# GpSimd steps held until a named VectorE step, and three groups of filler matmuls taken out

**Profile.** How to read it: one execution, slowest core, us unless ns; L and a number is a source line. 1 busy time by engine, 2 the same in 40 slices (tenths; PEclk the granted TensorE clock), 3 DMA queues, 4 the chain that set the end, 5 groups by cost and what they waited for, 6 DMA issues and landing times.

```text
span 169.1 us, 4534 instructions
## 1 busy us (share of the span) xinstructions
PE 152.1 (90%) x1941; PEld 128.0 (76%) x1948; DVE 123.7 (73%) x228; ACT 100.3 (59%) x152; POOL 84.6 (50%) x92
## 2 busy tenths in 40 slices
PE   7999999999088899999999999967899999999991
PEld 2777677887066665789989899846678899999991
DVE  1375878999939979999588999966570667654764
ACT  3139999996601574965955416644885362984730
POOL 5235059229992177303389400697794213248541
PEclk9999999999759999999999999999999999999998
DMA  5999930150000000001200022000010002000101
GB/s 142 363 394 420 356 97 4 48 209 4 0 0 4 0 4 0 0 4 62 93 31 4 6 87 100 0 4 4 6 62 4 0 0 66 0 0 4 62 0 62
DMA packets 8155, 11.43 MB, mean 68 GB/s; under 512 B 1092, under 2 KB 7108, under 8 KB 7752
## 3 DMA queue, kind: packets, MB, share of 16 engines
q1 hardware_dynamic: 7576, 11.08, 18.5%
q10 hardware_dynamic: 560, 0.07, 0.3%
HBM read 8.52 MB, written 1.06 MB: 57 GB/s over the span
## 4 chain that ended last, share of the span: by engine, by line
PE 68%; DVE 22%; issue 4%; ACT 4%; DVEq 0%; ACTq 0%
PE PS L1582 13%; PE PS L1600 7%; PE PS L1468 7%; PE PS L1495 5%; PE PS L1398 5%; PE PS L1552 4%; DVE nparts L958 3%; PE PS L1572 3%; PE PS L1525 3%; DVE half L1059 3%; PE PS L1505 3%; DVE wmag L1071 2%; PE PS L1476 2%; PE PS L1446 2%; PE PS L1560 2%
## 5 line engine op out<-in xcount | busy, mean ns | idle before, releaser
L958 DVE TENSOR_REDUCE nparts<-PS 128x6 f32<-128x768 f32 x32 | 29.1, 949 | 9.6 <-PE PS L1505 9.6
L1582 PE MATMUL PS<-h2p,wguT 128*128 128x256 f32 x240 | 30.8, 286 | 0.0
L1582 PEld LDWEIGHTS PS<-h2p,wguT 128*128 128x128 f32 x240 | 29.4, 191 | 0.4 <-DVE h2p L1001 0.2
L577 ACT ACTIVATE probs<-PS 128x768 f32<-128x768 f32 x32 | 23.9, 812 | 9.7 <-PE PS L1535 8.7
L343 POOL TENSOR_SCALAR_AFFINE_SELECT probs<-probs 128x1024 f32<-128x1024 f32 x12 | 13.7, 1143 | 12.0 <-ACT probs L577 11.9
L364 POOL TENSOR_TENSOR hsq<-hsq 128x512 f32<-128x512 f32 x11 | 14.2, 1295 | 7.6 <-ACT hsq L607 7.2
L1398 PE MATMUL PS<-warm 128*128 128x512 bf16 x21 | 8.5, 523 | 9.0 <-DVE nparts L958 7.7
L1468 PE MATMUL PS<-hT,wqk 128*128 128x256 f32 x64 | 15.2, 384 | 0.1
L593 ACT ACTIVATE sg<-PS 128x512 f32<-128x512 f32 x15 | 8.8, 592 | 10.1 <-PE PS L1582 9.8
L348 POOL TENSOR_TENSOR wg<-wpr,gate 128x512 f32<-128x512 f32 x4 | 7.9, 1990 | 12.7 <-PE PS L1572 6.6
L1005 DVE TENSOR_TENSOR hb<-sg,PS 128x512 f32<-128x512 f32 x15 | 10.2, 684 | 5.6 <-ACT sg L593 5.4
(11 more groups left out here) (147 smaller groups left out, 352.9 us busy)
## 6 DMA issues: line engine op xcount, KB each, us to landing
wraw<-in_w_gate_up SPq DMA_DIRECT2D x2, 1024.0 KB, 10.6
xs<-in_x SPq DMA_DIRECT2D x4, 256.0 KB, 6.1
wmod_sb<-in_wmod SPq DMA_DIRECT2D x1, 1024.0 KB, 10.3
wraw<-in_w_down SPq DMA_DIRECT2D x1, 1024.0 KB, 15.3
gate<-gates SPq DMA_DIRECT2D x1, 1024.0 KB, 4.6
k_stack<-k_stack SPq DMA_DIRECT2D x8, 128.0 KB, 2.1
out_x<-ob SPq DMA_DIRECT2D x8, 128.0 KB, 1.8
wmod_sb<-in_wmod SPq DMA_DIRECT2D x2, 256.0 KB, 3.9
```

The source lines that it names most:

```text
L577: return nc.scalar.activation(probs[:, u, 2 * h:2 * h + 2, :], two_banks(at)[:, :, 0:HW], ACT.Exp, scale=SCALE)
L958: return nc.vector.tensor_reduce(nparts[b % 2][:, u, 2 * h:2 * h + 2, 0:3], two_banks(at)[:, :, 0:HW].rearrange("p a (k n) -> p a k n", n= ...
L1582: last = mm(bank(at + g)[:, i * T:(i + 1) * T], wguT[:, n % CT, col:col + P], h2p[:, n // CT, n % CT, :], start=(n == 0), stop=(n == 2 * C ...
```

**Starting point.**

| | us |
|---|---|
| median of 3 runs | 169.44 |
| the profiled execution's own time | 170.82 |
| its span | 169.1 |
| TensorE busy | 152.1 (90%) |
| VectorE busy | 123.7 (73%) |
| ScalarE busy | 100.3 (59%) |
| GpSimd busy | 84.6 (50%) |
| mean granted TensorE clock | 0.975 |

**Task.**

```python
mod = (silu(c) @ wmod).reshape(4, 6, 1, 256)
sa, ca, ga, sb, cb, gb = (mod[:, i] for i in range(6))
ga = (2 * (ga >= 0) - 1) * maximum(abs(ga), 0.25)      # gb likewise
h = layernorm(x) * (1 + ca) + sa
x = x + ga * (causal_attention(h @ w_attn + b_attn) @ w_proj + b_proj)
h = layernorm(x) * (1 + cb) + sb
# per group of 64 weights, bf16: scale = mean|w|; w_hat = clip(round(w/scale), -1, 1) * scale
gate, up = split(h @ (w + (w_hat - w)).T)
hid = silu(gate) * up
x = x + gb * (rms_norm(hid) @ ternary(w_proj_ffn).T)
```

**Change tried.** Eighteen waits are added to GpSimd's list, each on a step of VectorE: the GpSimd step after it may not start before that VectorE step has ended. Two of them stand in the place of `wpr_in` and of `hidden_done`, and `proj_bias_done` is dropped there. Three calls of `keep_warm` (3, 4 and 2 matmuls) are taken out of TensorE's list, and waits that the new ones imply are dropped from TensorE and VectorE. No step computes anything else than before.

```diff
--- before.py
+++ after.py
@@ -388,19 +388,21 @@
             pool.wait_ge(moments1_done, 4)
             inverse_deviation1(3).then_inc(inverse_deviation1_done, 1)
             pool.wait_ge(gate_rows_out_done, 1)
+            pool.wait_ge(weight_signs_done, 1)
             gates().then_inc(gates_done, 1)
             pool.wait_ge(gate_in, 16)
-            pool.wait_ge(wpr_in, 16)
+            pool.wait_ge(scaled_done, 2)
             gated_proj(0).then_inc(gated_proj_done, 1)
             gated_proj(1).then_inc(gated_proj_done, 1)
-            pool.wait_ge(proj_bias_done, 1)
             biased_x(0).then_inc(biased_x_done, 1)
             biased_x(1).then_inc(biased_x_done, 1)
             pool.wait_ge(normalized1_done, 3)
             biased_x(2).then_inc(biased_x_done, 1)
             pool.wait_ge(normalized1_done, 4)
+            pool.wait_ge(ternary_done, 2)
             biased_x(3).then_inc(biased_x_done, 1)
             pool.wait_ge(exps_done, 10)
+            pool.wait_ge(less_weights_done, 2)
             causal(1, 0).then_inc(causal_done, 1)
             pool.wait_ge(exps_done, 12)
             causal(1, 1).then_inc(causal_done, 1)
@@ -410,14 +412,18 @@
             causal(1, 3).then_inc(causal_done, 1)
             pool.wait_ge(moments2_done, 1)
             inverse_deviation2(0).then_inc(inverse_deviation2_done, 1)
+            pool.wait_ge(above_half_done, 3)
             gated_proj(2).then_inc(gated_proj_done, 1)
             pool.wait_ge(project_out_done, 2)
+            pool.wait_ge(less_weights_done, 3)
             gated_proj(3).then_inc(gated_proj_done, 1)
             pool.wait_ge(moments2_done, 2)
+            pool.wait_ge(plus_weights_done, 3)
             inverse_deviation2(1).then_inc(inverse_deviation2_done, 1)
             pool.wait_ge(hidden_done, 1)
             squares(0, 0).then_inc(squares_pool, 1)
             pool.wait_ge(hidden_high_done, 2)
+            pool.wait_ge(hidden_low_dve, 1)
             hidden_low(nc.gpsimd, 0, 1).then_inc(hidden_low_pool, 1)
             pool.wait_ge(hidden_high_done, 3)
             hidden_low(nc.gpsimd, 0, 2).then_inc(hidden_low_pool, 1)
@@ -436,6 +442,7 @@
             pool.wait_ge(add_squares_done, 3)
             halve_squares(0).then_inc(halve_squares_done, 1)
             pool.wait_ge(hidden_high_done, 7)
+            pool.wait_ge(hidden_low_dve, 3)
             hidden_low(nc.gpsimd, 1, 2).then_inc(hidden_low_pool, 1)
             pool.wait_ge(square_sums_done, 1)
             squares(1, 1).then_inc(squares_pool, 1)
@@ -460,6 +467,7 @@
             pool.wait_ge(exps_done, 24)
             causal(2, 3).then_inc(causal_done, 1)
             pool.wait_ge(hidden_high_done, 8)
+            pool.wait_ge(output_done, 2)
             hidden_low(nc.gpsimd, 1, 3).then_inc(hidden_low_pool, 1)
             pool.wait_ge(exps_done, 26)
             causal(3, 0).then_inc(causal_done, 1)
@@ -476,17 +484,21 @@
             pool.wait_ge(mean_squares_done, 2)
             inverse_rms(1).then_inc(inverse_rms_done, 1)
             pool.wait_ge(moments2_done, 4)
+            pool.wait_ge(output_done, 4)
             inverse_deviation2(3).then_inc(inverse_deviation2_done, 1)
             pool.wait_ge(hidden_done, 9)
             squares(2, 0).then_inc(squares_pool, 1)
             pool.wait_ge(squares_act, 4)
             pool.wait_ge(squares_pool, 6)
+            pool.wait_ge(hidden_low_dve, 5)
             add_squares(2, 1).then_inc(add_squares_done, 1)
             pool.wait_ge(squares_act, 5)
             pool.wait_ge(add_squares_done, 7)
+            pool.wait_ge(h2_low_done, 4)
             add_squares(2, 2).then_inc(add_squares_done, 1)
             pool.wait_ge(squares_act, 6)
             pool.wait_ge(add_squares_done, 8)
+            pool.wait_ge(hidden_low_dve, 7)
             add_squares(2, 3).then_inc(add_squares_done, 1)
             pool.wait_ge(add_squares_done, 9)
             halve_squares(2).then_inc(halve_squares_done, 1)
@@ -495,13 +507,16 @@
             pool.wait_ge(mean_squares_done, 3)
             inverse_rms(2).then_inc(inverse_rms_done, 1)
             pool.wait_ge(squares_act, 8)
+            pool.wait_ge(output_done, 6)
             add_squares(3, 1).then_inc(add_squares_done, 1)
             pool.wait_ge(squares_act, 9)
             pool.wait_ge(add_squares_done, 10)
+            pool.wait_ge(hidden_low_dve, 8)
             add_squares(3, 2).then_inc(add_squares_done, 1)
-            pool.wait_ge(hidden_done, 16)
+            pool.wait_ge(hidden_low_dve, 10)
             squares(3, 3).then_inc(squares_pool, 1)
             pool.wait_ge(mean_squares_done, 4)
+            pool.wait_ge(hidden_low_dve, 11)
             inverse_rms(3).then_inc(inverse_rms_done, 1)
 
         @block.scalar
@@ -1185,7 +1200,6 @@
             dve.wait_ge(scales_out_dve, 6)
             dve.wait_ge(scales_out_act, 6)
             least_scales(2).then_inc(least_scales_done, 1)
-            dve.wait_ge(less_weights_done, 2)
             plus_weights(1).then_inc(plus_weights_done, 1)
             dve.wait_ge(least_scales_done, 3)
             above_half(2).then_inc(above_half_done, 1)
@@ -1733,7 +1747,6 @@
             scores_by_query(1, 1, 0, 6).then_inc(scores_by_query_done, 1)
             pe.wait_ge(maxima_done, 11)
             pe.wait_ge(exps_done, 7)
-            keep_warm(3, 0)
             scores_by_query(1, 2, 0, 2).then_inc(scores_by_query_done, 1)
             pe.wait_ge(exps_done, 8)
             pe.wait_ge(maxima_done, 12)
@@ -1859,17 +1872,15 @@
             pe.wait_ge(maxima_done, 28)
             pe.wait_ge(values_out_dve, 1)
             scores_by_query(3, 2, 4, 6).then_inc(scores_by_query_done, 1)
+            pe.wait_ge(stacked[3][1][1], 32)
             pe.wait_ge(exps_done, 17)
             pe.wait_ge(maxima_done, 29)
-            keep_warm(4, 0)
-            pe.wait_ge(stacked[3][1][1], 32)
             scores_by_query(3, 3, 0, 4).then_inc(scores_by_query_done, 1)
             pe.wait_ge(exps_done, 18)
             pe.wait_ge(maxima_done, 30)
             scores_by_key(2, 1, 2, 6).then_inc(scores_by_key_done, 1)
             pe.wait_ge(maxima_done, 31)
             pe.wait_ge(exps_done, 19)
-            keep_warm(2, 0)
             scores_by_key(2, 2, 0, 2).then_inc(scores_by_key_done, 1)
             pe.wait_ge(maxima_done, 32)
             pe.wait_ge(exps_done, 20)
@@ -1900,7 +1911,6 @@
             weigh_values(3, 0, 2).then_inc(weigh_values_done, 1)
             pe.wait_ge(divided_done, 6)
             turn_y(2, 3).then_inc(turn_y_done, 1)
-            pe.wait_ge(hidden_low_dve, 2)
             pe.wait_ge(exps_done, 31)
             down(1, 0, 0).then_inc(down_done, 1)
             pe.wait_ge(y_out_act, 2)
@@ -1909,7 +1919,6 @@
             pe.wait_ge(causal_done, 12)
             pe.wait_ge(weighed_out_act, 4)
             weigh_values(3, 1, 2).then_inc(weigh_values_done, 1)
-            pe.wait_ge(hidden_low_dve, 3)
             down(1, 1, 0).then_inc(down_done, 1)
             pe.wait_ge(weighed_out_act, 5)
             pe.wait_ge(residual_done, 3)
@@ -1971,7 +1980,6 @@
             pe.wait_ge(squares_pool, 7)
             pe.wait_ge(square_sums_done, 4)
             tile_square_sums(3, 0, 0).then_inc(tile_square_sums_done, 1)
-            pe.wait_ge(hidden_low_dve, 10)
             down_tile(3, 6).then_inc(down_tile_done, 1)
             pe.wait_ge(squares_act, 10)
             pe.wait_ge(tile_square_sums_done, 1)
```

**Effect.** Change in run time: -4.1%.

The changed kernel took 163.17 us (median of 4 runs, 161.95 to 164.50), the kernel before 169.84 us beside it (median of 4: 169.32, 169.44, 170.25 and one of 294.28 us). The ratio is 0.9593, with a 95% interval of 0.946 to 0.9725. Two of the four runs took 161.95 and 162.06 us at a mean granted clock of 0.994, the two others 164.28 and 164.50 us at 0.978; the experiments come back to that. The profiled execution took 161.95 us.

The account below looks back on a forecast made before the run. VectorE was taken to set the pace between 37 and 46 us, slowed beside GpSimd. 5.8 + 1.0 + 0.8 - 0.2 = 7.4 us off 169.4 gave 162.0 us, 8 times in 10 between 160.2 and 165.0 us.

Parts of the forecast that it names:

- The four weight steps: VectorE's bfloat16 steps between 37 and 46 us: about 4.6 us instead of 8.4 with GpSimd held, 3.8 us saved.
- The clock and the first fillers: After about 42 us: TensorE idles about 1 us, not 5, keeping full clock, 1.0 us; fillers before its quads gone, 1.06 us.
- `above_half(2)`: VectorE step on the chain, 2.29 us, should fall to about 1.2 us: 1.0 us saved.
- GpSimd's later start: GpSimd starts 5 us later, with shorter steps and results needed only from about 54 us: nothing charged.
- The late fillers: Fillers at 113.3 us (0.81 us) and near 117 us (0.4 us) gone: 0.8 us counted of the two.
- the unlikely branch: Clock cut without fillers near 43 and 112 to 118 us, late GpSimd steps: about 168 us; within 2%, chance 0.05.
- way to no gain: Clock cut in those gaps and late `biased_x` and `causal`, each giving back 2 to 3 us; within 2%, chance 0.05.
- The waits in the last part: Waits in the last 25 us move GpSimd steps by 0.1 to 0.3 us, costing perhaps 0.2 us.

**Why the prediction was right, and where its steps were off.**

The forecast was 162.0 us, within 160.2 to 165.0; measured were 163.17 us, 6.7 us below the 169.84 us of before. The forecast sum was 7.4 us; the traces show 8.1 us saved from `less_weights(0)` on, and a clock cut that the sum left out takes about 2.3 us back in half of the runs. These two errors offset each other, so that the median lies this near the forecast is in part luck. The main cause is the one that was named: between 37 and 46 us GpSimd's multiplications and VectorE's bfloat16 weight steps got in each other's way, and the maxima that TensorE waited for stood behind them. With only the wait of `gated_proj(0)` for `scaled(1)` added to the kernel before, it took 165.15 us instead of 170.47 us; with every other part of the change but that wait, it took 168.53 us (at least 166.50 us), against 163.17 us (at least 161.95 us) with it.

**The four weight steps, forecast 3.8 us: right.** The forecast was that these four VectorE steps run at their undisturbed length once GpSimd is held. In the two traces the stretch from `less_weights(0)` to `scaled(1)` went from 8.37 to 4.62 us, 3.75 us. One step takes 1.22 us with GpSimd quiet and up to 2.29 us beside it. Neither side gains by the overlap. The instructions of the gated weights on GpSimd, first of before and then of after (min/median/max in ns):

```profile
L348 POOL TENSOR_TENSOR wg<-wpr,gate x4: 1667/2022/2252, 36.8 to 75.7; 128x512 f32<-128x512 f32 x4
```

```profile
L348 POOL TENSOR_TENSOR wg<-wpr,gate x4: 1266/1270/1274, 41.2 to 68.7; 128x512 f32<-128x512 f32 x4
```

So a VectorE step is about 1.1 us shorter alone, nearly the 1.27 us of one GpSimd multiplication, as if they took turns. The Trainium skill, page "SBUF — State Buffer", section "Who interferes with whom", states that VectorE and GpSimd share one pair of SBUF ports under an exclusive lock, and that a VectorE instruction with two SBUF inputs contends with a GpSimd instruction that reads SBUF. The traces agree with it, also in what it exempts, a VectorE instruction with at most one SBUF input: the maxima, which read PSUM alone, took 1.81 and 1.82 us for two beside a busy GpSimd.

**The clock and the first fillers, forecast 2.06 us: right.** The forecast was 1.0 us from a TensorE that keeps its full clock, and 1.06 us from the first group of fillers (3 matmuls before `scores_by_query(1, 2, 0, 2)`) being gone. From the end of `scaled(1)` to the end of the maxima of batch element 1, quad 3 of its heads, written (1, 3), the traces show 8.11 us before and 5.83 us after, 2.28 us. Before, TensorE did nothing from 42.0 to 46.5 us and then had a granted clock of 0.50 until about 50.7 us; after, it idled about 1 us and kept 1.00. That the long stand costs the clock here was shown from both sides: with the one wait alone the clock stayed at 1.00 there, without it TensorE was at 0.50 from 46.5 to 50.7 us again. The two parts depend on each other. With only the one wait, and so with the fillers at full clock, the stretch took 6.57 us, 0.74 us more than after; with only the fillers taken out, and so with the clock halved from about 46 us on, it took 6.45 us, 0.62 us more than after. So each is worth 0.6 to 0.7 us once the other is done, and more before that. What the cut costs in other executions is less sure: runs of the kernel before at a mean clock of 0.990 (170.47 us, and later 169.61, 170.63 and 172.25 us) were not clearly shorter than those at 0.974 to 0.983 (170.14 to 171.54 us).

**`above_half(2)`, forecast 1.0 us: the step was right, what it passed on was mis-sized.** This VectorE step was to become shorter by 1.0 us on the chain. It fell from 2.29 to 1.22 us, but up to the maxima of (2, 0) only 0.59 us arrived. The prediction charged nothing for GpSimd's later start. In fact the masks `causal(1, 0)` to `(1, 3)`, held until `less_weights(1)` had ended, came onto the chain that ended last for 4.28 us: the second weighing of element 1 waited 0.60 us for them, 0.27 us before. The first line is of before, the second of after:

```profile
65.66 1.51 PE L1552 MATMUL PS<-probs,vz 128*32 128x256 f32 x32 [0.27 <-POOL probs L343]
```

```profile
59.00 1.51 PE L1566 MATMUL PS<-probs,vz 128*32 128x256 f32 x32 [0.60 <-POOL probs L343]
```

Behind it TensorE was busy for 4.87 of the 5 us from 60 us and for all of the next 15, so it and no longer VectorE set the pace there. Where the first group of fillers stood in, with all the waits, the scores came later, the same weighing waited 0.27 us, and this stretch took 31.52 us instead of 31.98. So of the 0.74 us that the first group costs, 0.46 us came back as waiting for the masks, and its removal was worth 0.3 us in the changed kernel.

**The late fillers, forecast 0.8 us: too small, and one price was put only into the unlikely branch.** These are the two groups of 4 and 2 matmuls that stood near 113 and 117 us. Between the first maxima of (3, 2) and the weighing of (2, 1) the trace after is 1.40 us shorter (10.50 to 9.10 us); with only these two groups put back it was 10.51 us again, and the kernel took 163.44 us instead of the 162.0 us of the changed kernel's shorter runs. But without them the clock is halved behind that passage in some executions: for about 3.4 us in one trace, in which the stretch took 10.71 us instead of 9.10, and for about 7 us in the traces of two other kernels without these groups. The changed kernel's four runs took 161.95 and 162.06 us at a mean clock of 0.994, and 164.28 and 164.50 us at 0.978. With the late groups back the mean clock was never under 0.992 in six runs (nor in four with all three groups back); with only the first group back five of eight runs had 0.978 to 0.989, and a trace shows the clock at 0.65 and 0.50 from 110 to 114 us. The prediction named this cut near 112 to 118 us as part of its way to no gain, at 2 to 3 us; it is real, came in about half of the runs, and the runs with it are about 2.3 us longer. It is what moved the median from 162.0 to 163.17 us. The changed kernel's own longer runs were not traced, so that their cut lies there rests on these other kernels. Not every longer run is of this kind: 164.48 and 164.67 us with the late groups back, and 168.27 us with the one wait alone, came at mean clocks of 0.995 to 1.000, and what lengthened them is open.

All fillers together are therefore worth little: with the waits alone the kernel took 163.91 us, 0.7 us more than with the whole change, and its runs spread by 0.7 us instead of 2.5 us.

**The waits in the last part, forecast to cost 0.2 us: they cost nothing.** From the weighing of (2, 1) to the end the two traces differ by 0.04 us. TensorE works without a break there. All seventeen other waits together, with the dropped waits of the other engines, are worth 1.0 to 1.2 us (from 164.96 or 165.15 us, without or with one long run, to 163.91 us).

**What to carry to other kernels.**

When two engines' steps on the same memory are both about twice as long while they overlap, look which of them stands before a waiting TensorE, and start the other behind it: one wait can give back the overlap and also the clock that TensorE loses when it stands still. A wait at one place moves the held engine's work onto its next steps, so follow those to the point where their results are needed. Fillers behind a wait cost their own time on the chain, but where TensorE stands often they may be what keeps the clock; take them out one group at a time, and look at the spread and the mean clock of several runs, not at one trace.

**What was not expected of the hardware.**

With only the first of the three groups of fillers put back into the changed kernel, the clock was halved after a stretch in which TensorE never stood still for more than 1.2 us: it was busy 0.85, 1.59 and 1.41 us of three windows of 2 us from 104 us on, and then had a clock of 0.65 and 0.50. The changed kernel's trace shows nearly the same stretch, busy 0.84, 1.35 and 1.56 of 2 us from 104 to 110 us, and a clock of 1.00 throughout. The Trainium skill, page "TensorE: Matmul & The Clock Gate", section "A second HAM failure mode: psum-queue depth-cycling", tells of frequent short stands between groups of matmuls that make the clock go back and forth (HAM is that page's name for what sets it). These runs agree in that the clock fell behind such stands, once in each of the traces that show it there. They show besides that the same program differs from execution to execution, with mean clocks of 0.994 and 0.978 for the changed kernel. Busy time does not tell them apart: with the late fillers back TensorE was busy for 0.63, 2.00 and 0.77 us of the same windows, stood for up to 1.37 us, and kept a clock of 1.00.
